# Softmax sums and guard move to the query bank, score slots alternate by tile, and query pieces go ahead of key halves in even rounds

## The diff under test

Sums and guard are computed in the query bank `Qb` instead of slot `SL` 0: the sums in two halves of 512 queries (rounds 5 and 6), the guard in round 11. Score tiles alternate strictly between the two slots, and the rope matmuls of tiles r and r + 1 always follow each other (8 batches a head; before, 7 of two tiles and 2 of one). In even rounds the query pieces come ahead of the half key unit. VectorE empties the query units in its rounds 5, 11 and 15 (before 4, 9 and 14), computes the guard after the add of round 11, finishes the head before in round 9, and rotates in rounds 12 to 15.

```diff
--- before.py
+++ after.py
@@ -589,34 +589,18 @@
 
 
 
-    USES = ["S0", "S1", "SUM"] + [f"S{r}" for r in range(2, 11)] + ["GUARD"] + [
-        f"S{r}" for r in range(11, 16)]
-    FIRST, SECOND = (0, 3, 5, 7, 9, 12, 14), (1, 4, 6, 8, 10, 13, 15)
-
-    QSTART = [0, 3, 5, 7, 10, 12, 15, 17, 19, 22, 24, 27, 29, 31, 34, 36, 36]
+    QROUNDS = [3, 2, 3, 2, 2, 0, 0, 2, 4, 2, 4, 0, 4, 3, 5, 0]
+    QSTART = [sum(QROUNDS[:r]) for r in range(17)]
     QCOL = [2 * ND, 2 * ND, 0, 0, ND, ND]
 
-    def slot_of(r):
-        return USES.index(f"S{r}") % 2
-
-    def t_slot_free(t, h, use):
-
-        p = USES.index(use) - 2
-        if p < 0 and h == 0:
-            return
-        hp = h if p >= 0 else h - 1
-        if USES[p] == "SUM":
-            if hp >= 1:
-                t.wait_ge(s_ln, hp)
-        elif USES[p] == "GUARD":
-            if hp + 1 < NH:
-                t.wait_ge(s_neg, hp + 2)
-        else:
-            t.wait_ge(s_exp, 16 * hp + int(USES[p][1:]) + 1)
+    def t_slot_free(t, h, r):
+
+        if 16 * h + r >= 2:
+            t.wait_ge(s_exp, 16 * h + r - 1)
 
     def t_nope(t, h, r, first):
         for c in range(2):
-            inst = t.matmul(SL[slot_of(r)][:, c * 512:(c + 1) * 512],
+            inst = t.matmul(SL[r % 2][:, c * 512:(c + 1) * 512],
                             k_nT[h % 2][:, r * 128:(r + 1) * 128],
                             q_nT[h // 2 % 2][h % 2][:, c * 512:(c + 1) * 512],
                             start=first, stop=not first)
@@ -639,15 +623,14 @@
             t.wait_ge(s_rope, p + 1)
             if h == 0:
                 t.wait_ge(s_neg, 1)
-        if r in SECOND:
+        if r % 2 == 1:
             t_nope(t, h, r, False).then_inc(s_sc, 1)
             return
-        t_slot_free(t, h, f"S{r}")
+        t_slot_free(t, h, r)
         t_nope(t, h, r, True)
         t_rope(t, h, r, False).then_inc(s_sc, 1)
-        if r in FIRST:
-            t_slot_free(t, h, f"S{r + 1}")
-            t_rope(t, h, r + 1, True)
+        t_slot_free(t, h, r + 1)
+        t_rope(t, h, r + 1, True)
 
     def t_kv_half(t, h, r):
 
@@ -676,25 +659,39 @@
         for m in range(m0, m1):
             u, k = divmod(m, QRK)
             c = u % 2
-            if k == 0 and 6 * p + u > 0:
-                t.wait_ge(s_que, 6 * p + u)
+            if k == 0:
+                if 6 * p + u > 0:
+                    t.wait_ge(s_que, 6 * p + u)
+                if p >= 1 and u == 0:
+                    t.wait_ge(s_neg, 2 * p - 1)
+                if p >= 1 and u % 3 == 1 and 2 * p - 2 + u // 3 >= 1:
+                    t.wait_ge(s_ln, 2 * (2 * p - 2 + u // 3))
+                if p >= 1 and u % 3 == 2:
+                    t.wait_ge(s_neg, 2 * p + u // 3)
             inst = t.matmul(Qb[:], wqb_b[p % 2][:, k, QCOL[u]:QCOL[u] + 128],
                             q_cT[:, k, c * 512:(c + 1) * 512],
                             start=(k == 0), stop=(k == QRK - 1))
             if k == QRK - 1:
                 inst.then_inc(s_qu, 1)
 
+    def query_units(h, n):
+
+        return 6 * min(h // 2 + 1, NP) + (3 * (h % 2) + n if h // 2 + 1 < NP else 0)
+
     def t_guard(t, h):
+
         t.wait_ge(s_sqk, h + 1)
-        if h >= 1:
-            t_slot_free(t, h - 1, "GUARD")
+        if h == 0:
+            t.wait_ge(s_sqkr, 2)
+            t.wait_ge(s_que, 6)
         else:
-            t.wait_ge(s_sqkr, 2)
-        g = SL[0]
-        t.matmul(g[:, 0:S // 8], ones128, sq_k, start=True, stop=False)
-        t.matmul(g[:, 0:S // 8], ones128, sq_kr, start=False, stop=True)
-        t.matmul(g[:, 512:512 + Q // 8], ones128, sq_q, start=True, stop=False)
-        t.matmul(g[:, 512:512 + Q // 8], ones128, sq_qr,
+            t.wait_ge(s_que, query_units(h - 1, 2))
+        if h >= 2:
+            t.wait_ge(s_ln, 2 * (h - 1))
+        t.matmul(Qb[:, 0:S // 8], ones128, sq_k, start=True, stop=False)
+        t.matmul(Qb[:, 0:S // 8], ones128, sq_kr, start=False, stop=True)
+        t.matmul(Qb[:, 256:256 + Q // 8], ones128, sq_q, start=True, stop=False)
+        t.matmul(Qb[:, 256:256 + Q // 8], ones128, sq_qr,
                  start=False, stop=True).then_inc(s_gmm, 1)
 
     def t_values(t, h, r):
@@ -710,8 +707,19 @@
                             start=(r == 0), stop=(r == KT - 1))
         inst.then_inc(s_pv, 1)
 
-    def t_sums(t, h):
+    def t_sums(t, h, c):
+
         t.wait_ge(s_add, 15 * h + 15)
+        if c == 0:
+            t.wait_ge(s_que, query_units(h + 1, 1))
+            t.wait_ge(s_neg, h + 2)
+        else:
+            t.wait_ge(s_ln, 2 * h + 1)
+        t.matmul(Qb[:], ones128, acc_b[:, c * 512:(c + 1) * 512],
+                 start=True, stop=True).then_inc(s_sum, 1)
+
+    def t_last_sums(t):
+        t.wait_ge(s_add, 15 * NH)
         for c in range(2):
             inst = t.matmul(SL[0][:, c * 512:(c + 1) * 512], ones128,
                             acc_b[:, c * 512:(c + 1) * 512], start=True, stop=True)
@@ -741,20 +749,21 @@
                     t.wait_ge(s_wqb[pn % 2], 16 * (pn // 2 + 1))
                 if r == 0 and h + 1 < NH:
                     t.wait_ge(s_wkvb[(h + 1) // 2 % 2], 16 * ((h + 1) // 4 + 1))
-                if r == 1 and h >= 1:
-                    t_slot_free(t, h, "SUM")
-                    t_sums(t, h - 1)
-                if r == 10 and h + 1 < NH:
-                    t_guard(t, h + 1)
                 if r + 1 < KT:
                     t_scores(t, h, r + 1)
                 elif h + 1 < NH:
                     t_scores(t, h + 1, 0)
-                if h + 1 < NH:
+                if r % 2 == 1 and h + 1 < NH:
                     t_kv_half(t, h + 1, r)
                 if pn < NP:
                     o = 36 * (h % 2)
                     t_query_part(t, pn, o + QSTART[r], o + QSTART[r + 1])
+                if r in (5, 6) and h >= 1:
+                    t_sums(t, h - 1, r - 5)
+                if r == 11 and h + 1 < NH:
+                    t_guard(t, h + 1)
+                if r % 2 == 0 and h + 1 < NH:
+                    t_kv_half(t, h + 1, r)
                 t_values(t, h, r)
 
     def s_kv_out(s, h, n):
@@ -772,18 +781,27 @@
             hf, rf = divmod(e - NPT, 16)
             s.wait_ge(s_pv, e - NPT + 1)
             s.wait_ge(s_add, 15 * hf + max(rf, 1))
-        s.activation(out=PT[e % NPT], in_=SL[slot_of(r)][:], func=AF.Exp,
+        s.activation(out=PT[e % NPT], in_=SL[r % 2][:], func=AF.Exp,
                      bias=negB[h % 2], scale=CSCALE).then_inc(s_exp, 1)
 
-    def s_sum_log(s, h):
-        s.wait_ge(s_sum, h + 1)
+    def s_sum_log(s, h, c):
+        s.wait_ge(s_sum, 2 * h + c + 1)
         if h >= 1:
             s.wait_ge(s_out, h)
-        s.activation(out=lns_f, in_=SL[0][:], func=AF.Ln,
+        s.activation(out=lns_f[:, c * 512:(c + 1) * 512], in_=Qb[:], func=AF.Ln,
                      scale=LNSCALE).then_inc(s_ln, 1)
 
-    def s_sum_recip(s, h):
-        s.wait_ge(s_ln, h + 1)
+    def s_sum_recip(s, h, c):
+        r = lns_f[:, c * 512:(c + 1) * 512]
+        s.wait_ge(s_ln, 2 * h + c + 1)
+        s.activation(out=r, in_=r, func=AF.Exp, scale=-1.0,
+                     bias=lnb_col).then_inc(s_rcp, 1)
+
+    def s_last_sums(s):
+        s.wait_ge(s_sum, 2 * NH - 1)
+        s.wait_ge(s_out, NH - 1)
+        s.activation(out=lns_f, in_=SL[0][:], func=AF.Ln, scale=LNSCALE).then_inc(s_ln, 1)
+        s.wait_ge(s_ln, 2 * NH - 1)
         s.activation(out=lns_f, in_=lns_f, func=AF.Exp, scale=-1.0,
                      bias=lnb_col).then_inc(s_rcp, 1)
 
@@ -795,18 +813,17 @@
         s_exps(s, 0, 0)
         for h in range(NH):
             for r in range(KT):
-                if r == 1 and h >= 1:
-                    s_sum_log(s, h - 1)
                 if r + 1 < KT:
                     s_exps(s, h, r + 1)
                 elif h + 1 < NH:
                     s_exps(s, h + 1, 0)
                 if r % 2 == 1 and h + 1 < NH:
                     s_kv_out(s, h + 1, r // 2)
-                if r == 1 and h >= 1:
-                    s_sum_recip(s, h - 1)
-        s_sum_log(s, NH - 1)
-        s_sum_recip(s, NH - 1)
+                if r in (5, 6) and h >= 1:
+                    s_sum_log(s, h - 1, r - 5)
+                if r in (7, 8) and h >= 1:
+                    s_sum_recip(s, h - 1, r - 7)
+        s_last_sums(s)
 
     def v_query_out(v, p, u):
         c = u % 2
@@ -850,8 +867,8 @@
 
     def v_guard(v, h):
         v.wait_ge(s_gmm, h + 1)
-        v.reduce_max(out=gmax[:, 0:1], in_=SL[0][:, 0:S // 8], axis=AX.X)
-        then_read(v, v.reduce_max(out=gmax[:, 1:2], in_=SL[0][:, 512:512 + Q // 8],
+        v.reduce_max(out=gmax[:, 0:1], in_=Qb[:, 0:S // 8], axis=AX.X)
+        then_read(v, v.reduce_max(out=gmax[:, 1:2], in_=Qb[:, 256:256 + Q // 8],
                                   axis=AX.X))
         v.tensor_scalar(out=negB[h % 2], in0=gmax[:, 0:1], scalar1=gmax[:, 1:2],
                         scalar2=-CSCALE / 2.0, op0=ALU.add,
@@ -868,7 +885,7 @@
             return
```

(20 more changed lines are left out.)

## The program it belongs to

```python
q_c = rmsnorm(x @ w_qa);  q = q_c @ w_qb            # 1536 -> 32 heads x (128 + 64)
kv = x @ w_kva                                       # 512 + 64
k_nope, v = split(rmsnorm(kv[:512]) @ w_kvb)         # 32 heads x (128 + 128)
scores = (q_nope @ k_nope.T + rope(q_rope) @ rope(k_rope).T) * 192 ** -0.5
out = softmax(scores) @ v                            # then @ w_o
```

## Baseline

| what | value |
|---|---|
| time before, median of 3 runs | 2575.15 us (2571.75 to 2576.51) |
| span of the profiled execution, slowest core | 2577.0 us |
| the other cores in it | 2560.9 to 2572.8 us |
| TensorE matmul busy, whole span | 2390.9 us (93%) |
| VectorE busy / ScalarE busy | 1245.8 us (48%) / 1083.7 us (42%) |
| 700 to 1300 us (attention): TensorE busy in each 100 us | 94.61 to 96.29 us |
| the same: VectorE busy / ScalarE busy in each 100 us | 68.59 to 73.49 / 63.70 to 64.99 us |
| granted TensorE clock in these stretches | 1.00 |
| TensorE's waits from 290 to 1440 us, all lines together | 46.8 us |
| of these `PC` on VectorE's copy `oc` / `Qb` on VectorE's `ropes` | 7.0 us, 14 times / 6.9 us, 15 times |
| exponential of a tile (L775) / add of a tile (L872), mean | 1113 ns / 1230 ns |
| emptying half of a rotary query unit (L820; two in a row make a unit), mean | 689 ns |

### Profiler output for the unedited kernel

The page is one execution under the profiler, slowest core; times in us unless marked ns, Lnnn a source line. Parts: engine busy times, 40 slices in busy tenths (PEclk is TensorE's granted clock), DMA queues, the critical chain, the costliest instruction groups (busy, mean ns, idle before and its releaser), DMA issues.

```text
span 2577.0 us, 38721 instructions; the slowest of 8 cores (2560.9 to 2577.0 us)
## 1 busy us (share of the span) xinstructions
PE 2390.9 (93%) x13793; PEld 1112.9 (43%) x14064; DVE 1245.8 (48%) x1689; ACT 1083.7 (42%) x1217; POOL 244.2 (9%) x428
## 2 busy tenths in 40 slices
PE   3889998999999999999999997999999998999994
PEld 1555444444444444444444443444445444444442
DVE  2774002777767676777776675110223333333224
ACT  2764113666666666666666665000223211121002
POOL 0111000111011111111011100000000000001000
PEclk8999999999999999999999999999999999999997
DMA  9566631666776666666766458844666765667664
GB/s 224 171 196 115 102 66 19 70 80 80 89 88 77 80 85 81 78 78 83 93 82 78 58 66 164 195 142 154 206 186 188 211 180 165 202 205 244 216 203 163
DMA packets 49355, 339.23 MB, mean 132 GB/s; under 512 B 13840, under 2 KB 13840, under 8 KB 26640
## 3 DMA queue, kind: packets, MB, share of 16 engines
q0 software_dynamic: 32464, 159.50, 41.1%
q1 hardware_dynamic: 16704, 177.22, 21.5%
HBM read 429.07 MB, written 92.27 MB: 202 GB/s over the span
## 4 chain that ended last, share of the span: by engine, by line
PE 80%; DMA 6%; DVE 6%; issue 5%; ACT 3%; DVEq 0%; ACTq 0%; POOL 0%; SPq 0%; POOLq 0%
PE MB L1092 31%; PE Qb L681 8%; PE PC L707 7%; PE SL L619 7%; PE UP L277 7%; PE SL L628 5%; PE KVb L660 4%; PE KP L252 4%; PE KVb L667 4%; DMA xh<-xb 2%; DMA xp<-xb 2%; ACT PT L775 2%; DMA wp<-wo_s 1%; DVE acc L872 1%; DVE ropes L820 1%
## 5 line engine op out<-in xcount | busy, mean ns | idle before, releaser
L775 ACT ACTIVATE PT<-SL,negB 128x1024 bf16<-128x1024 f32 x512 | 569.8, 1113 | 358.4 <-PE SL L628 181.6
L872 DVE TENSOR_TENSOR acc<-acc,PT 128x1024 f32<-128x1024 f32 x416 | 511.6, 1230 | 273.8 <-ACT PT L775 269.0
L1092 PE MATMUL MB<-wp,ln2T 128*128 128x512 bf16 x2002 | 454.4, 381 | 4.4 <-DVE ofh L1348 1.8
L1092 PE MATMUL MB<-wp,out_all 128*128 128x512 bf16 x2004 | 444.5, 381 | 9.2 <-DMA wp<-wo_s 7.0
L681 PE MATMUL Qb<-q_cT,wqb 128*128 128x512 bf16 x1120 | 317.7, 379 | 9.9 <-DVE ropes L820 7.3
L707 PE MATMUL PC<-PT,v 128*128 128x512 bf16 x1011 | 301.7, 379 | 13.2 <-DVE oc L879 8.7
L619 PE MATMUL SL<-q_nT,k_nT 128*128 128x512 bf16 x962 | 291.1, 379 | 17.1 <-DVE negB L856 13.7
L1092 PEld LDWEIGHTS MB<-wp,out_all 128*128 128x128 bf16 x2048 | 200.0, 98 | 246.1 <-issue 11.1
L1092 PEld LDWEIGHTS MB<-wp,ln2T 128*128 128x128 bf16 x2048 | 200.0, 98 | 241.2 <-issue 7.7
L1351 DVE BATCH_NORM_STATS2 stt<-ofh 128x6 f32<-128x512 bf16 x128 | 88.8, 694 | 344.6 <-ACT ofh L1221 338.0
L277 PE MATMUL UP<-ln1T_own,wqa 128*128 128x512 bf16 x768 | 169.7, 379 | 0.6
(11 more groups left out here) (146 smaller groups left out, 2038.1 us busy)
## 6 DMA issues: line engine op xcount, KB each, us to landing
wp<-wo_s SPq DMA_DIRECT2D x32, 2048.0 KB, 10.3
wp<-wb_s SPq DMA_DIRECT2D x32, 2048.0 KB, 11.2
xh<-xb SPq DMA_DIRECT2D x32, 1024.0 KB, 7.5
wo_s<-wo POOLq DMA_DIRECT2D x16, 2048.0 KB, 23.4
wb_s<-wbt POOLq DMA_DIRECT2D x16, 2048.0 KB, 23.0
wqb<-wqb POOLq DMA_DIRECT2D x16, 1152.0 KB, 16.8
xp<-xb POOLq DMA_DIRECT2D x64, 256.0 KB, 10.7
wqa<-wqa POOLq DMA_DIRECT2D x12, 1024.0 KB, 10.1
```

Of the source, the lines that this page charges most:

```text
L775: s.activation(out=PT[e % NPT], in_=SL[slot_of(r)][:], func=AF.Exp, bias=negB[h % 2], scale=CSCALE).then_inc(s_exp, 1)
L872: v.tensor_tensor(out=acc_b if r == KT - 1 else acc_f, in0=acc_f, in1=PT[e % NPT], op=ALU.add).then_inc(s_add, 1)
L1092: inst = t.matmul(MB[tt][:], act, WP[pc % 3][:, k2, :], start=(k == 0), stop=(k == 31 and st < 2))
```

## Timing with the edit

New time over old: 1.0284, so slower.

| what | before | after |
|---|---|---|
| time, median | 2575.15 us (2571.75 to 2576.51, 3 runs) | 2649.09 us (2646.37 to 2655.46, 4 runs) |
| ratio to before, 95% interval | 1 | 1.0284 (1.0259 to 1.0308) |
| profiled execution's own time / span of its slowest core | 2577.0 us span | 2655.46 us / 2653.9 us |
| attention, first score matmul to first matmul of the output projection | 438.0 to 1594.7: 1156.7 us | 440.9 to 1670.6: 1229.7 us |
| TensorE matmul busy in that stage | 1093.32 us | 1108.48 us |

The kernel became 74 us slower, and on its slowest core the attention stage grew by 73.0 us. Every core shows it: the spans are 2629.2 to 2653.9 us, against 2560.9 to 2577.0, and the stage is 67.5 to 73.0 us longer.

A forecast was written before the change was run, and what follows sets the result against it. TensorE's in-order stream was taken to bound the attention, so its waits were summed: 105 us added minus 40 removed, less some overlap, about +57 us, giving 2632 us, likely between 2600 and 2655.

The forecast's parts named there:

- What bounds the kernel: In the attention, TensorE bounds: idle only 4 to 5 us in each 100 us, every round passing its in-order stream.
- The guard: Round 11: the guard's result comes after the add of tile 12; TensorE waits 2.0 us a head, 61 us in 30 heads.
- The first half of the sums: Round 5: sums wait until VectorE empties the first query unit behind the add of tile 5; 1.25 us a head, 36 us.
- The end of a head: End of even heads: rotation and third query unit one round later, so `PC` and `Qb` wait longer, some 8 us.
- the 8 us taken off for overlap: In the total: 105 us added minus 40 removed, less some overlap, was put at about +57 us.
- the added side: New TensorE waits in attention: guard 61 us, sums 36 us, end of even heads some 8 us; together 105 us.
- the removed side: Attention costs removed: score slot 12.6 us, most of `KVb` 11.9, `Qb` 6.9, rope batches 6; together some 40 us.
- The other side: First query unit and guard emptied before the adds; waits under 0.5 us a head, 2553 us; chance of faster 0.09.

## Afterwards

### Why the prediction was right, and where its sizes were off

**The main cause.** The change gave the bank of the query units two more uses a head, the softmax sums and the guard (the bound on the next head's scores), and VectorE's reads of that bank stand in its program behind adds that wait for ScalarE's exponentials. In the attention stage TensorE waited 38.7 us for the first half of the sums and 63.2 us around the guard, measured from the start of one matmul to the start of the next. It is shown by moving nothing but VectorE's instructions: with the first two query units of a head emptied one round earlier and the guard computed ahead of the add of tile 12, the kernel took 2574.89 to 2577.86 us instead of 2649.09, within 0.2% of the kernel before (2573.55 and 2574.16 us beside it).

**What bounds the kernel.** The forecast took TensorE's in-order stream as the bound and summed its waits. That held: the attention stage grew by 73.0 us on the slowest core, while TensorE's matmul busy time in it rose by only 10 to 17 us on the eight cores, and part of that is stall, since the first 0.16 us of every stall count as busy.

**The guard.** Forecast: its result 4.6 us after the round starts, TensorE's release at 4.75, its arrival at 2.7, 2.0 us a head, 61 us. Measured: 4.8 and 4.94 us in the head looked at, 63.2 us in the sum. The wait has two parts, one ahead of the guard's matmuls (for the second query unit) and one behind them (for the guard's result), and the forecast took only the end of the second as decisive. That was tested: with the second unit emptied earlier and the guard left, the kernel took 2641.72 to 2647.04 us, no shown difference from 2649.09, and the wait behind the guard grew from 36.3 to 60.2 us. With the guard alone moved ahead of the add it took 2622.17 us (2620.72 to 2629.84).

**The first half of the sums.** Forecast: TensorE released about 4.8 us after round 4 starts in an even head, having arrived at 3.2, and 36 us in all. Measured: 4.86 and 3.23 us in the head looked at, and 38.7 us in all. The unit was ready, VectorE idle for 0.82 us, and the add of tile 5 stood in front. With the first unit alone emptied ahead of that add the kernel took 2619.50 and 2623.00 us.

**The end of a head.** Forecast: 8 us more at the end of even heads, for the third query unit and for the value bank `PC`. Measured: 6.9 us, in waits too short for an entry in the profile, and only in part where they were forecast: 4.1 us for the third unit at the end of even heads, nothing more for `PC` there (11.2 us before and after, on a core with a complete trace), and 2.7 us for `PC` at the end of odd heads instead.

**The step that missed: the size of the total.** The forecast was +57 us: 105 added, 40 removed, and 8 taken off for overlap. The time rose by 74 us, close to the upper end of the stated range (2655 us), and the stage by 73.0 us, 16 more than forecast. First, the 8 us taken off for overlap aren't there: the waits stand one behind the other in one in-order stream, and their plain sum, with 2.2 us more for the first weights of the output projection, gives 73.5 us. Second, the added side was 116 us, not 105, mainly because the wait of the second sums half for the logarithm of the first (7.3 us) was not in the sum; 27 of these 30 waits have no entry in the profile, since they hide in the modelled end of a matmul. Third, the removed side was 45 us, not 40: 14.9 us of waits for the guard in a score slot, 14.8 at the key bank, 8.7 at the query bank and 6.4 for the rope batches. Each of those waits costs 0.16 us more than is listed; the list of waits for the key bank (11.9 us in the forecast) errs the other way too, since where a matmul's record is lacking it counts 0.21 us as waiting. These three give 8 + 11 - 5 = 14 of the 16 us, and the longer wait for the weights the other 2.

**The other side.** The way in which it could have become faster was that VectorE frees the bank before the adds hold it back, with 2553 us as its time. With VectorE's order mended the kernel took 2574.89 to 2577.86 us and not 2553: waits of 24.0 us for the sums' logarithm and 15.2 us for the guard's round trip were left. One part of what was to be removed is a gain by itself: the kernel before with only the query pieces put ahead of the key halves in even rounds took 2560.52 us, 13 us less (ratio 0.9944, 0.9926 to 0.9962). The smaller number of rope batches is worth 6.4 us by the traces (0.10 us on entry and on leaving, 576 and 512 times); it was not run alone, and neither was the strict alternation of the score slots.

### What to carry to other kernels

Before a shared PSUM bank gets another use, ask where in the in-order program of the engine that empties it the emptying stands, and what the instruction in front waits for: an idle engine and a ready bank don't help if the next instruction is an add whose input is late. Two waits in a row on the busiest engine may end at one event; price the event, not the waits, and expect a fix of the first alone to bring little: here 26.9 us of the first wait went and 23.9 us came back in the second. And try the parts of a bundled change alone: here one part by itself made the kernel 13 us faster, while the whole made it 74 us slower.

### What the runs showed of the hardware

Going from 128-row matmuls to the 64-row ones of the rope part and back costs TensorE 0.10 us each way: scores at 1476.55, rope at 1477.08, 0.53 us instead of 0.43, and the key half at 1477.62, 0.54 us after it instead of 0.43. The Trainium skill, "TensorEngine Tiling (Array Packing)", section "Key Properties", says that a change of the tiling mode drains TensorE. The trace agrees in that every such change has its loss, 0.10 us here; that a drain is what the loss consists of, it doesn't show.

The logarithm of half the queries took 0.59 us where that of all had taken 1.02 us, and the exponentials behind them 0.73 us in place of 1.17: two halves cost more than one whole. ScalarE's busy time in the stage rose from 744.71 to 755.53 us.
